# Batch 0's scores as float32 products, batch 1's swapped pairs from TensorE, other parts written once

## What was changed

Batch 0's rotated q and k go to DRAM and back in float32, unsplit, into borrowed buffers (8 rows for each head, with 3 rows of ones and maxima behind), and its M and E matmuls are float32 over 8 and 11 rows. The ones for k and the clearing of the values' buffer are done by VectorE; exponents of heads in the last quad of batch 0 wait for all E matmuls of the batch, as k lies in their buffer. Batch 1's swapped pairs come from two float32 matmuls and two copies by ScalarE. For batches 1 to 7 each part is written to DRAM once, and the loads repeat it: 56 rows for each head in place of 48, the last eight by a transfer of their own, which holds one more of the products. The order of every engine's list and the banks in USES are new; only the beginning of TensorE's is shown.

```diff
-TERMS = 6
+TERMS = 7
...
 
-Q_SLOTS = (slice(0, 3), slice(3, 6, 2), slice(4, 5))
-K_SLOTS = (slice(2, 5), slice(1, 6, 4), slice(0, 1))
-SLOTS_OF_PART = (3, 2, 1)
+MAIN = 6 * HD
 
...
 
-        z_self = [nc.dram_tensor(f"z_self{b}", [2, TERMS, P, S], BF16, kind="Internal").ap() for b in range(B)]
+        z_first = nc.dram_tensor("z_first", [2, P, S], F32, kind="Internal").ap()
...
         qk_parts = sb("qk_parts", [P, 2, 2, 3, S], BF16)
-        q_rows = sb("q_rows", [P, BUFS, PER_HALF, S], BF16)
-        k_rows = sb("k_rows", [P, BUFS, PER_HALF, S], BF16)
+        qk_rows = sb("qk_rows", [P, BUFS, 2, PER_HALF, S], BF16)
...
         maxx_stage = sb("maxx_stage", [P, 2, S])
+
+        q_first = x1_bias[:].rearrange("p b t d -> p b (t d)")
+        k_first = probs[:, QUADS - 1, :, :, :].rearrange("p a t s -> p (a t) s")
+        first_stage = max_stage[:].rearrange("p b k s -> p (b k s)").bitcast(F32).rearrange("p (k s) -> p k s", s=S)
...
                 sp.wait_ge(*taken("qkp", b))
-                if b > 1:
-                    sp.wait_ge(rope_sin, b - 1)
+                sp.wait_ge(rope_sin, b - 1)
                 for half in range(2):
                     sp.dma_start(qk_swapped[64 * half:64 * (half + 1), :, :], qk[64 * (1 - half):64 * (2 - half), b - 1, :, :]
                                  ).then_inc(qk_swap_in, 16)
 
-            def first_image_q(b, part):
-                sp.wait_ge((first_p1, first_p2, first_p3)[part][0], b + 1)
-                sp.dma_start(z_self[b][0].rearrange("s p c -> p s c")[:, Q_SLOTS[part], :],
-                             qk_parts[:, b, 0, part:part + 1, :].to_broadcast([P, SLOTS_OF_PART[part], S])).then_inc(z_out[b][0], 16)
-
-            def image(b, j, part):
-                sp.wait_ge((p1_done, p2_done)[part], b)
-                slots = (Q_SLOTS, K_SLOTS)[j][part]
-                sp.dma_start(z_self[b][j].rearrange("s p c -> p s c")[:, slots, :],
-                             qk_parts[:, b % 2, j, part:part + 1, :].to_broadcast([P, SLOTS_OF_PART[part], S])).then_inc(z_out[b % 2][j], 16)
-
-            def image_third(b):
-                sp.wait_ge(p3_done, b)
-                third = z_self[b].rearrange("j s p c -> p (j s) c")[:, Q_SLOTS[2].start:TERMS + K_SLOTS[2].start + 1:TERMS + K_SLOTS[2].start - Q_SLOTS[2].start, :]
-                sp.dma_start(third, qk_parts[:, b % 2, :, 2, :]).then_inc(z_third_out[b % 2], 16)
+            def first_image_q():
+                sp.wait_ge(first_sum[0], 1)
+                sp.dma_start(z_first[0], qk_rope[:, 0, :]).then_inc(z_first_out[0], 16)
+
+            def image(b, part):
+                sp.wait_ge((p1_done, p2_done, p3_done)[part], b)
+                sp.dma_start(z_parts[b][:, 0, part, :, :].rearrange("j p c -> p j c"), qk_parts[:, b % 2, :, part, :]
+                             ).then_inc(z_out[b % 2][part], 16)
+
+            def first_load_q():
+                sp.wait_ge(z_first_out[0], 16)
+                for a in range(2):
+                    sp.dma_start(q_first[HALF * a:HALF * a + HD, :, :].rearrange("p i c -> p (i c)"),
+                                 z_first[0].rearrange("(r a i) c -> r a (i c)", r=HD, a=2)[:, a, :]).then_inc(q_in[0], 16)
...
             def load_q(b):
+                for part in range(2):
+                    sp.wait_ge(z_out[b % 2][part], images_out(b))
+                if b > BUFS:
+                    sp.wait_ge(*made(last_exponents(b - BUFS), b - BUFS))
+                parts = z_parts[b][0, :, 0:2, :, :].rearrange("o s (r a i) c -> o (s r) a (i c)", r=HD, a=2)
+                for a in range(2):
+                    sp.dma_start(q_rows[HALF * a:HALF * a + MAIN, b % BUFS, :, :],
+                                 parts[:, :, a, :].to_broadcast([3, 2 * HD, PER_HALF * S])).then_inc(q_in[b % BUFS], 16)
+
+            def load_k(b):
+                for part in range(3):
+                    sp.wait_ge(z_out[b % 2][part], images_out(b))
+                sp.wait_ge(k_ones, 1)
+                if b > BUFS:
+                    sp.wait_ge(*made(last_exponents(b - BUFS), b - BUFS))
+                parts = z_parts[b][1, :, :, :, :].rearrange("o s (r a i) c -> o (s r) a (i c)", r=HD, a=2)
+                for a in range(2):
+                    sp.dma_start(k_rows[HALF * a:HALF * a + MAIN, b % BUFS, :, :],
+                                 parts[:, :, a, :].to_broadcast([2, 3 * HD, PER_HALF * S])).then_inc(k_in[b % BUFS], 16)
+
+            def load_tail(b):
...
+                ends = z_parts[b].rearrange("j o s p c -> (j o s) p c")[2:4, :, :].rearrange("n (r a i) c -> r n a (i c)", r=HD, a=2)
...
+                    sp.dma_start(qk_rows[HALF * a + MAIN:HALF * a + SROWS, b % BUFS, :, :, :], ends[:, :, a, :]
+                                 ).then_inc(tail_in[b % BUFS], 16)
...
 
+            def swapped_proj(b):
+                pe.wait_ge(wq_in, 16)
+                pe.wait_ge(wk_in, 16)
+                pe.wait_ge(xT_in[b], 16)
+                for turn_before in earlier("qks", b):
+                    pe.wait_ge(*turn_before)
+                o = misc("qks", b)
+                pe.matmul(o[:, 0:S], const("wqs"), xT[:, b, :], start=True, stop=True)
+                mm = pe.matmul(o[:, S:2 * S], const("wks"), xT[:, b, :], start=True, stop=True)
+                written_by(mm, "qks", b)
...
 
+            def operands(b, a, more):
+                if b:
+                    return q_rows[:, b % BUFS, :, :], k_rows[:, b % BUFS, :, :], slice(HALF * a, HALF * a + SROWS + more)
+                return q_first, k_first, slice(HALF * a, HALF * a + HD + more)
...
                 for turn_before in earlier(use, b):
                     pe.wait_ge(*turn_before)
                 for e in range(2):
                     for a in range(2):
-                        rows = slice(HALF * a, HALF * a + SROWS)
-                        mm = pe.matmul(score(use, b)[:, (2 * a + e) * S:(2 * a + e + 1) * S], q_rows[rows, b % BUFS, 2 * g + e, t * P:(t + 1) * P],
-                                       k_rows[rows, b % BUFS, 2 * g + e, :], start=True, stop=True)
+                        q, k, rows = operands(b, a, 0)
+                        mm = pe.matmul(score(use, b)[:, (2 * a + e) * S:(2 * a + e + 1) * S], q[rows, 2 * g + e, t * P:(t + 1) * P],
...
-                        rows = slice(HALF * a, HALF * a + SROWS + AROWS)
-                        mm = pe.matmul(score(use, b)[:, (2 * a + kt) * S:(2 * a + kt + 1) * S], k_rows[rows, b % BUFS, 2 * g + e, kt * P:(kt + 1) * P],
-                                       q_rows[rows, b % BUFS, 2 * g + e, :], start=True, stop=True)
+                        q, k, rows = operands(b, a, AROWS)
+                        mm = pe.matmul(score(use, b)[:, (2 * a + kt) * S:(2 * a + kt + 1) * S], k[rows, 2 * g + e, kt * P:(kt + 1) * P],
+                                       q[rows, 2 * g + e, :], start=True, stop=True)
                 written_by(mm, use, b)
 
@@ TensorE order, its beginning @@
+            v_proj(0)
+            first_proj(0, 1)
             first_proj(0, 0)
+            swapped_proj(1)
+            v_proj(1)
             qk_proj(1)
-            first_proj(0, 1)
-            v_proj(0)
-            v_proj(1)
             vx_proj(1)
+            vx_proj(0)
             kx_proj()
...
-            def first_part1(b, j):
-                act.wait_ge(first_sum[j], b + 1)
-                nc.scalar.copy(qk_parts[:, b, j, 0, :], qk_rope[:, j, :]).then_inc(first_p1[j], 1)
-
-            def first_image_k(b, part):
-                act.wait_ge((first_p1, first_p2, first_p3)[part][1], b + 1)
-                nc.scalar.dma_start(z_self[b][1].rearrange("s p c -> p s c")[:, K_SLOTS[part], :],
-                                    qk_parts[:, b, 1, part:part + 1, :].to_broadcast([P, SLOTS_OF_PART[part], S])).then_inc(z_out[b][1], 16)
-
-            def first_part2(b, j):
-                act.wait_ge(first_r1[j], b + 1)
-                nc.scalar.copy(qk_parts[:, b, j, 1, :], qk_rest[:, j, :]).then_inc(first_p2[j], 1)
+            def first_image_k():
+                act.wait_ge(first_sum[1], 1)
+                nc.scalar.dma_start(z_first[1], qk_rope[:, 1, :]).then_inc(z_first_out[1], 16)
+
+            def first_load_k():
+                act.wait_ge(z_first_out[1], 16)
+                act.wait_ge(first_ones, 1)
+                for a in range(2):
+                    nc.scalar.dma_start(k_first[HALF * a:HALF * a + HD, :, :].rearrange("p i c -> p (i c)"),
+                                        z_first[1].rearrange("(r a i) c -> r a (i c)", r=HD, a=2)[:, a, :]).then_inc(k_in[0], 16)
...
+            def swapped_copy(b):
+                act.wait_ge(*made("qks", b))
+                act.wait_ge(wq_in, 16)
+                act.wait_ge(wk_in, 16)
+                nc.scalar.activation(qk_swapped[:, 0, :], misc("qks", b)[:, 0:S], ACT.Identity, bias=const("bqs"))
+                ins = nc.scalar.activation(qk_swapped[:, 1, :], misc("qks", b)[:, S:2 * S], ACT.Identity, bias=const("bks"))
```

(390 more changed lines are left out.)

781 lines of the change are left out of this document (298 added, 483 removed), and 44 rows, old and new, of the table USES.

## What the kernel has to compute

```python
q = q * cos_pos + _rotate_half_interleaved(q) * sin_pos
k = k * cos_pos + _rotate_half_interleaved(k) * sin_pos
scores = jnp.einsum('bhqd,bhkd->bhqk', q, k) / jnp.sqrt(8)   # 16 heads of 8
probs = jax.nn.softmax(scores, axis=-1)
ctx = jnp.einsum('bhqk,bhkd->bhqd', probs, v)
```

## Baseline

| | before |
|---|---|
| time, median of two runs (us) | 213.81 (212.81 to 214.81) |
| profiled execution, its own time (us) | 216.24 |
| span of the profile (us) | 214.3 |
| TensorE busy | 193.1 us, 90% |
| VectorE busy | 161.0 us, 75% |
| ScalarE busy | 133.4 us, 62% |
| GpSimd busy | 113.7 us, 53% |
| DMA | 28.68 MB in 28465 packets, 134 GB/s |
| HBM read, written | 14.72 MB, 11.27 MB |
| mean granted clock of TensorE | 0.927 |

### One profiled run, no edit

One profiled execution on the slowest core, in us unless ns is written; L12 is line 12 of the kernel. 1 busy time (PEld: TensorE's weight loads), 2 busy tenths in 40 slices (PEclk: granted clock), 3 DMA queues, 4 the chain that ended last, 5 costly groups with the idle time before them and its releaser, 6 DMA issues.

```text
span 214.3 us, 5551 instructions
## 1 busy us (share of the span) xinstructions
PE 193.1 (90%) x1854; PEld 133.2 (62%) x1854; DVE 161.0 (75%) x340; ACT 133.4 (62%) x230; POOL 113.7 (53%) x161
## 2 busy tenths in 40 slices
PE   7887868898988889999949999999999999999991
PEld 5675522343544464665638575786769799888990
DVE  1554989989999999989980999961872668467744
ACT  2366347638787796697833867989848815655360
POOL 9999968868898956944030215240215223034513
PEclk9999555569999999999985999999999999999999
DMA  6979986929965794696552201054202341000011
GB/s 150 391 218 223 228 183 170 256 60 232 296 156 143 191 271 135 208 209 180 152 157 69 85 19 33 24 140 155 76 6 81 103 121 70 6 29 24 0 52 49
DMA packets 28465, 28.68 MB, mean 134 GB/s; under 512 B 5774, under 2 KB 23694, under 8 KB 28438
## 3 DMA queue, kind: packets, MB, share of 16 engines
q1 hardware_dynamic: 27115, 27.51, 47.8%
q10 hardware_dynamic: 1323, 0.82, 1.3%
HBM read 14.72 MB, written 11.27 MB: 121 GB/s over the span
## 4 chain that ended last, share of the span: by engine, by line
PE 56%; DVE 7%; DMA 5%; issue 5%; POOL 4%; SPq 1%; ACT 0%; POOLq 0%; DVEq 0%
PE banks L704 10%; PE banks L852 7%; PE banks L863 6%; PE banks L689 4%; DVE max_parts L1601 4%; PE banks L790 4%; PE banks L804 4%; PE banks L791 3%; PE banks L766 3%; PE banks L769 3%; PE banks L665 3%; DMA q_rows<-z_self 2%; PE banks L832 2%; PE banks L814 2%; DMA z_self<-qk_parts 2%
## 5 line engine op out<-in xcount | busy, mean ns | idle before, releaser
L1601 DVE TENSOR_REDUCE max_parts<-banks 128x4 f32<-128x1024 f32 x64 | 74.8, 1214 | 5.8 <-PE banks L665 5.7
L1284 ACT ACTIVATE probs<-banks 128x1024 f32<-128x1024 f32 x64 | 63.4, 1028 | 15.8 <-PE banks L689 14.9
L2008 POOL TENSOR_TENSOR rstd<-mean_var,minus_half 128x2 f32<-128x2 f32 x23 | 16.0, 699 | 47.4 <-DVE mean_var L1635 47.2
L704 PE MATMUL banks<-probs,v_ones 128*32 128x256 f32 x512 | 34.5, 395 | 0.0
L665 PE MATMUL banks<-k_rows,q_rows 48*128 48x256 bf16 x256 | 26.9, 307 | 7.8 <-DMA q_rows<-z_self 5.5
L689 PE MATMUL banks<-q_rows,k_rows 51*128 51x256 bf16 x256 | 24.9, 290 | 2.7 <-DVE max_parts L1601 1.4
L1596 DVE TENSOR_REDUCE maxx_parts<-banks 128x16 f32<-128x1024 f32 x16 | 19.2, 1220 | 6.4 <-PE banks L769 6.2
L665 PEld LDWEIGHTS banks<-k_rows,q_rows 48*128 48x128 bf16 x256 | 10.5, 100 | 21.7 <-issue 12.6
L704 PEld LDWEIGHTS banks<-probs,v_ones 128*32 128x32 f32 x512 | 14.2, 112 | 13.3 <-issue 6.9
L790 PE MATMUL banks<-mask_parts,key_of_row 128*128 128x256 f32 x64 | 18.5, 321 | 2.8 <-DMA qx_slots<-maxx_stage 2.8
L1327 ACT ACTIVATE probsx<-banks 128x1024 f32<-128x1024 f32 x16 | 16.1, 1028 | 7.7 <-PE banks L791 7.4
(11 more groups left out here) (125 smaller groups left out, 368.0 us busy)
## 6 DMA issues: line engine op xcount, KB each, us to landing
k_rows<-z_self SPq DMA_DIRECT2D x16, 192.0 KB, 3.8
q_rows<-z_self SPq DMA_DIRECT2D x16, 192.0 KB, 4.6
qx_slots<-z_qx SPq DMA_DIRECT2D x8, 384.0 KB, 3.6
z_self<-qk_parts SPq DMA_DIRECT2D x15, 192.0 KB, 4.2
z_self<-qk_parts SPq DMA_DIRECT2D x22, 128.0 KB, 2.6
z_qx<-qx_parts SPq DMA_DIRECT2D x8, 256.0 KB, 3.2
qk_swapped<-qk SPq DMA_DIRECT2D x14, 128.0 KB, 4.3
xT_sb<-x SPq DMA_DIRECT2D x4, 256.0 KB, 4.2
```

Source lines behind the costliest of these rows:

```text
L704: mm = pe.matmul(misc(use, b)[STRIP * h:STRIP * (h + 1), 0:S], v_ones[:, b % 2, kt, HQ * g + h, cell], probs[:, g, h, kt, :], start=(g % 2 ...
L1284: ins = nc.scalar.activation(probs[:, g, e:HQ:2, :, :].rearrange("p a t s -> p a (t s)"), score(use, b).rearrange("p (a c) -> p a c", a=2) ...
L1601: ins = nc.vector.tensor_reduce(out, score(use, b).rearrange("p (a e k) -> p a e k", a=2, k=S), AX.X, ALU.max)
```

## Timing with the edit

Run time went up by 38.1%.

The changed kernel takes 297.38 us (median of 11 runs, 293.7 to 299.21) against 214.22 us for the kernel before on the same chip (10 runs, 212.81 to 215.53): a ratio of 1.381, 95% interval 1.3736 to 1.3883. It is 83 us slower.

The account below looks back on a forecast made before the run. It took the start as waiting for batch 0's score rows, then VectorE as fullest, and TensorE as full from 120 us. 213.8 - 4 + 2 (float32) - 1 (image traffic) = 210.8 us, range 204.5 to 216.5.

Parts of the forecast that it names:

- The images of the others halve in bytes, which helps only where transfers wait.: Image traffic of the batches after batch 1: half the bytes, counted as 1 us saved for shorter image traffic.
- a way to 219 us: Half clock through batch 0's float32 scores, longer waits in the TensorE-bound last stage; 4 us lost twice; slower by over 2%: 0.14.
- The first score group comes at about 16 us, 4 us earlier.: Batch 0's start: casts, subtractions and two of three writes go; a write and a load remain after q's rotation, 6 us.
- A float32 group, two side by side, about 0.50 us.: Batch 0's float32 scores on TensorE: 0.25 us each step; sixteen groups add 4.5 us at full clock, 9 at half.
- eight maximum groups: Batch 0's float32 maximum groups hide behind reductions of 1.2 us; the exponent groups don't all, costing 1 to 4 us.
- 1.4% less that the sum promised: Whole kernel: 213.8 - 4 + 2 (float32) - 1 (shorter image traffic) = 210.8 us.
- VectorE would take up an earlier start: After batch 0's start VectorE was taken as the fullest engine, 9.36 and 9.50 us of 10; start 4 us earlier.

## Review

### Why the prediction was wrong

**The main cause.** Of the 83 us between 214 and 297 us, about 66 come from the shape of the row loads. To write each part once, the change lets the load repeat it, with the repeat as the outermost dimension of the source: 3 for q, 2 for k. Such a load keeps a few of the 16 DMA engines busy: the changed kernel's profile has their mean busy share at a tenth and about 50 GB/s during a load, and 14.8 to 15.8 us from the last issue of a batch's loads where the kernel before had 4.68. With the same repeats issued as transfers of 16 and 24 rows, and nothing else changed, the changed kernel took 231.2 us; with the copies written to DRAM again and loaded as 48 adjacent rows, 231.9 us. The kernel before, given only a gap in DRAM that makes the outermost dimension 2, took 311.25 us. With 8 outermost the kernel before took 223 to 229. With the repeat kept but moved inside 8 rows, the changed kernel took 236.6 us, so reading a row several times is not what costs. That the outermost dimension acts through the number of engines is read from the busy share and from the graded times at 48, 8 and 2; no view names the engines.

**The step that failed.** "The images of the others halve in bytes, which helps only where transfers wait." This step counted bytes written and put the loads at no change, since their bytes hardly changed; it never asked how they were spread. Bytes fell from 28.68 to 25.56 MB, and the loads became three times as long. TensorE stood still for the rows six times, 58 us together, and the waiting has followers: its granted clock falls from 0.927 to 0.826 in the mean, and transfers issued meanwhile land late (GpSimd waited 48.5 us for swapped pairs, against 6.6 before, and 19.4 with the repeats apart). The prediction also named a way to 219 us: half clock through all of batch 0's float32 scores, and longer waits in the last stage. Its first half came in part (granted clock 0.55 over 20 to 40 us, 0.67 over 40 to 60 us), its second did not: the last stage, 220 to 260 us, has TensorE at 20.00 of 20 us twice, as before.

**"The first score group comes at about 16 us, 4 us earlier."** It came at 19.75 us, 0.3 us earlier. The write and the load were estimated at 6 us together; the matmul began 6.7 us after k's write was issued at 13.04 us. But q's rotation itself moved from 10.04 to 12.26 us. The new order begins TensorE with batch 0's values, which wait 1.81 us for their weights, and a projection matmul behind them took 0.85 us until about 12 us, twice as long as later. TensorE was busy for 13.80 of the 13.85 us up to the first score, so in this execution its own list left no room for an earlier one. With the repeats issued apart, the profiled execution had short projections from 6.3 us on: q was rotated at 9.94 us, as early as before, and the first score came at 17.55 us, 2.5 us earlier. The forecast looked at what was cut from the chain, and left out what TensorE has to do ahead of the first score.

**"A float32 group, two side by side, about 0.50 us."** It took 1.06 us at full clock and 2.00 at half. The sum read a row of "x16" as sixteen matmuls in four steps of 0.25 us, but a float32 matmul leaves two records in the trace: the program issues 8 for each PV group, and the row shows 16. So a step costs 0.50 us, not 0.25, and the added TensorE time is about 16 x 0.84 = 13 us at full clock rather than 4.5. Nor did the eight maximum groups hide behind the reductions, as the prediction had it: at half clock such a group takes 2.01 us and a reduction 1.22 us, and from 22 to 30 us TensorE was busy all 8 us at a granted clock of 0.51 while VectorE was busy for 4.95. Taking only the upper bf16 halves of batch 0's operands, on top of the repeats apart, cut TensorE's busy time by 11.1 us and the time by 4.6 us (231.2 to 226.6, on two chips whose kernels before took 215.9 and 215.4), a step in time that is not clear of the scatter between runs.

**The sum as a whole.** Even with the loads mended the change doesn't pay. Against 1.4% less that the sum promised, it stands 7 to 9% above before with either mend, repeats issued apart (ratio 1.0717) or copies written (1.0897), and 5% above (1.0506, interval 1.0297 to 1.0716) when the float32 cost is taken out of the first. That VectorE would take up an earlier start is not borne out: between 40 and 60 us of the changed kernel with written copies TensorE was busy for 19.63 of 20 us at about half clock, and VectorE had 11.2 of 20 us where it had 18.8 before. Which part of the change costs the remaining 15 to 18 us is not shown: the new order of the lists, the seventh term and the longer issue lists were not tried one by one.

### What to carry to other kernels

Before a transfer's bytes, look at the outermost dimension of both its sides: a repeat or a gap that put 2 or 3 there made these loads three times as long with the bytes unchanged. Put a larger dimension outside (16, 24 and 48 rows did well here, 8 cost something), or issue the repeats as transfers of their own; the repeat may stay inside. When a load is slow, the DMA share in a stretch where little else runs helps to tell a narrow transfer (a tenth here) from a crowded one. And where a row counts instructions, compare the count with the program's own before dividing: float32 matmuls show two for each.

### What the runs showed that was not expected

- A narrow load delays others. With the 3- and 2-row shapes, images that had taken 2.6 us from issue to landing took 5.4 us in the median, and a feed-forward weight transfer of 578 KB took 16.9 us in place of 6.1, though the engines as a whole were busy for about 0.3 of the time. With the repeats issued apart the two are back at 2.7 and 5.1 us. That these transfers queue on the few engines that the load occupies is inferred, not seen.
- Issuing can take longer too. A single write of an image held SyncE for at most 1.15 us in the kernel before, but for up to 4.43 us in the changed kernel and up to 5.49 us in the kernel before with 2 outermost; with the repeats issued apart it was at most 1.31 us. Why is open.
- Eight outermost already costs. With 8 in place of 48, the row loads in the chain took 5.6 to 6.5 us, and the kernel at least 3% more.
- The start is uneven: the same first four projection matmuls took 0.43 us each in one profiled execution, 0.79 to 0.87 in three others, and two at each length in a fifth, with a granted clock of 1.00 in the rows of all. The reason is open. The first score came at 17.55 us there, and between 19.2 and 19.9 us in the four other profiles with the new order.
